# Attention over 8 images: seven images turned by transposing DMAs from fp16 halves instead of fp32 transposes on TensorE

**Trace summary.** The page is one execution under the profiler, slowest core; times in us unless marked ns, Lnnn a source line. Parts: engine busy times, 40 slices in busy tenths (PEclk is TensorE's granted clock), DMA queues, the critical chain, the costliest instruction groups (busy, mean ns, idle before and its releaser), DMA issues.

```text
span 1728.1 us, 27071 instructions
## 1 busy us (share of the span) xinstructions
PE 1703.2 (99%) x8692; PEld 861.7 (50%) x8692; DVE 1037.8 (60%) x1568; ACT 772.6 (45%) x1074; POOL 165.1 (10%) x186
## 2 busy tenths in 40 slices
PE   7989999999999999999999999999999999999998
PEld 4545545545445445445445445455455454454454
DVE  6965655655565565665556656556556555655554
ACT  3544444444444444444444444444444444444442
POOL 3120111100111100111000111001111001000000
PEclk8999999999999999999999999999999999999999
DMA  9444434354344434444434444445343453444443
GB/s 295 86 74 85 83 75 85 73 109 84 74 80 82 104 74 84 85 97 85 84 74 85 103 80 81 76 85 107 75 85 73 85 109 73 80 85 78 104 82 83
DMA packets 552593, 155.58 MB, mean 90 GB/s; under 512 B 532992, under 2 KB 551552, under 8 KB 552576
## 3 DMA queue, kind: packets, MB, share of 16 engines
q1 hardware_dynamic: 552576, 155.36, 45.1%
HBM read 12.71 MB, written 8.39 MB: 12 GB/s over the span
## 4 chain that ended last, share of the span: by engine, by line
PE 95%; DVE 3%; ACT 1%; DMA 0%; issue 0%; SPq 0%; DVEq 0%; ACTq 0%
PE ps L388 38%; PE ps L377 37%; PE ps L352 9%; PE ps L339 9%; PE ps L450 1%; DVE img_max L648 1%; DVE wqk L711 1%; DVE row_max L783 1%; DMA wqk<-in_L_conv_W_qkv_dram 0%; ACT wqk L582 0%; ACT probs L577 0%; PE ps L362 0%; PE ps L295 0%; DVE row_fac L719 0%; DVE q_t L697 0%
## 5 line engine op out<-in xcount | busy, mean ns | idle before, releaser
L377 PE MATMUL ps<-x_turn,q_t 128*128 (+1 forms) x3072 | 704.8, 379 | 0.4 <-issue 0.4
L388 PE MATMUL ps<-probs_t,x_nat 128*128 128x512 f16 x3072 | 704.2, 379 | 0.5 <-DVE y_t L704 0.3
L577 ACT ACTIVATE probs<-ps,exp_bias,exp_scale 128x1024 f32<-128x1024 f32 x256 | 308.2, 1204 | 513.3 <-DVE exp_bias L790 513.3
L377 PEld LDWEIGHTS ps<-x_turn,q_t 128*128 128x128 f16 x3072 | 300.6, 98 | 361.4 <-issue 0.6
L388 PEld LDWEIGHTS ps<-probs_t,x_nat 128*128 (+1 forms) x3072 | 300.4, 98 | 336.9 <-issue 2.2
L711 DVE TENSOR_TENSOR wqk<-probs,wqk 128x1024 f16<-128x1024 f32 x256 | 319.5, 1248 | 233.4 <-ACT wqk L582 233.4
L783 DVE TENSOR_REDUCE row_max<-ps 128x1 f32<-128x1024 f32 x256 | 312.9, 1222 | 169.1 <-PE ps L377 165.4
L582 ACT ACTIVATE wqk<-ps,exp_bias,exp_scale 128x1024 f16<-128x1024 f32 x256 | 306.6, 1198 | 0.0
L539 ACT ACTIVATE q_t<-ps 128x512 f16<-128x512 f32 x128 | 76.4, 597 | 399.8 <-PE ps L339 399.5
L339 PE MATMUL ps<-x_turn,a_w 128*128 (+1 forms) x768 | 190.0, 384 | 7.8 <-DVE q_t L697 6.2
L352 PE MATMUL ps<-m_w,y_t 128*128 (+1 forms) x1488 | 182.7, 273 | 0.0
(11 more groups left out here) (68 smaller groups left out, 328.5 us busy)
## 6 DMA issues: line engine op xcount, KB each, us to landing
x_res<-in_x_dram SPq DMA_DIRECT2D x8, 1024.0 KB, 11.7
out_dram<-x_res SPq DMA_DIRECT2D x16, 512.0 KB, 3.8
probs_t<-wqk SPq DMA_TRANSPOSE x256, 4.2
wqk<-in_L_conv_W_qkv_dram SPq DMA_DIRECT2D x4, 512.0 KB, 6.5
wv<-in_L_conv_W_qkv_dram SPq DMA_DIRECT2D x2, 512.0 KB, 11.0
wo<-in_L_conv_W_out_dram SPq DMA_DIRECT2D x1, 1024.0 KB, 11.3
bias<-in_L_conv_b_out_dram SPq DMA_DIRECT2D x1, 128.0 KB, 9.5
```

Of the source, the lines that this page charges most:

```text
L377: mm = pe.matmul(ps[:, S_BANK + 2 * (t % 2) + j, :], q_t[:, l, c, q0:q0 + P], rhs, start=first, stop=(c == CT - 1 and (l, r) == (1, 0)))
L388: mm = pe.matmul(ps[:, Y_BANK + c, :], lhs, probs_t[:, par_group, r, j, :], start=(j == 0 and (l, r) == (0, 0)), stop=(j == JT - 1 and (l, ...
L577: act.activation(probs[:, t % 2, :], scores_of_tile, ACT.Exp, bias=exp_bias[:, t % 2:t % 2 + 1], scale=exp_scale[:, half:half + 1], accum_ ...
```

**Starting point.**

| What | Value |
|---|---|
| measured time, median of 3 | 1730.75 us |
| span of the profiled execution | 1728.1 us |
| PE busy | 1703.2 us (99%), 8692 instructions |
| VectorE busy | 1037.8 us (60%) |
| ScalarE busy | 772.6 us (45%) |
| GpSimd busy | 165.1 us (10%) |
| DMA queue 1 | 552576 packets, 155.36 MB, 45.1% of 16 engines |
| scores L377 on PE | 704.8 us, x3072 |
| weighted sum L388 on PE | 704.2 us, x3072 |
| quarter transposes L450 on PE | 16.8 us, x112 |

**Reference program.**

```python
# x (8, 32, 32, 256) f32; W_qkv (256, 4*768); W_out (1024, 256); b_out (256)
xf = x.reshape(8, 1024, 256)
qkv = einsum('bnc,cd->bnd', xf, W_qkv).reshape(8, 1024, 4, 768)
q, k, v = split(qkv, 3, axis=-1)
atten = softmax(einsum('bihd,bjhd->bijh', q, k) * 256 ** -0.5, axis=2)
res = einsum('bijh,bjhd->bihd', atten, v).reshape(8, 1024, 1024)
out = einsum('bnd,dc->bnc', res, W_out) + b_out + xf
```

**Change tried.** Image 0 is still turned on PE. For images 1 to 7 SP waits until GpSimd has split the quarter, and issues four transposing DMAs: for each of the two fp16 halves and each of two blocks of 128 rows, `x_nat` (128 x 256) to `x_turn` (128 x 2 x 128). They stand in SP's order after the turn of tile t = 1 of the pair's second half. PE loses the fp32 transposes and waits for the semaphore of the landed DMAs; ScalarE and VectorE lose their evictions; GpSimd no longer waits, after the first pair, for PE to have read `stage`.

```diff
+            def turn_quarter(k, q, par):
+                sp.wait_ge(xn_split, HEADS + k + 1)
+                sp.sem_inc(turns_begun, 1)
+                for i in range(2):
+                    for j in range(QT_TILES):
+                        o = (q * QT_TILES + j) * C
+                        src = x_nat[:, bass.ds(par * (2 * XSIZE) + (i * XSIZE + o), C)]
+                        dst = x_turn[:, bass.ds(par * 2 + i, 1), :, o // CT:o // CT + P].rearrange(
+                            "p a c n -> p (a c) n")
+                        sp.dma_start_transpose(dst, src).then_inc(x_landed, 16)
...
                     for t in range(GT):
+                        if half and t == 2 and prep:
+                            turn_quarter(k, q, par)
                         turn_tile(k, half, t, later)
...
                     if t == 0:
                         pe.wait_ge(q_split, 2 * f + 2)
-                        pe.wait_ge(xt_split, HEADS * (k // HEADS) + 4)
+                        if not later:
+                            pe.wait_ge(xt_split, 4)
+                        elif not half:
+                            pe.wait_ge(x_landed, 64 * k if prep else 64 * (PAIRS - HEADS))
...
-                        if t == 0 and half:
-                            pe.wait_ge(xt_split, HEADS * ((k + 1) // HEADS) + 2)
+                        if t == 0 and half and later:
+                            pe.wait_ge(x_landed, 64 * k if prep else 64 * (PAIRS - HEADS))
...
-                    if prep and half and t == 2:
-                        pe.wait_ge(stage_ready, k + 1)
-                        pe.wait_ge(xt_split, k + HEADS)
-                        if later:
-                            pe.wait_ge(x_scale_ready, 2)
-                        else:
-                            pe.wait_ge(wv_kept, HEADS)
-                        for c in range(CT):
-                            for j in range(QT_TILES):
-                                mm = pe.transpose(ps[:, XT_BANK, c * QUARTER + j * P:c * QUARTER + (j + 1) * P],
-                                                  stage[:, j * C + c * P:j * C + (c + 1) * P], ident[:])
-                        mm.then_inc(x_turned, 1)
...
-                    if prep and half and t == 2:      # ScalarE, and the same on VectorE
-                        xt_quarter(XT_BANK, (((k // HEADS) + 1) % 2) * 2, k % HEADS, k + HEADS + 1)
...
-                pool.wait_ge(x_turned, k + HEADS)
+                if not later:
+                    pool.wait_ge(x_turned, HEADS)
```

**Predicted.** The prediction took the kernel to be bound by TensorE (PE) where the change acts: 1730.75 us less 12.0 us for 28 groups of transposes, evictions and DMAs counting nothing, gave 1718.7, predicted as 1719 us, range 1714 to 1729.

**Outcome.** The kernel now needs 0.97% less time.

The changed kernel takes 1713.26 us (median of 4 runs, 1712.47 to 1714.5) against 1730.32 us of the kernel before in the same comparison: ratio 0.9903, interval 0.9889 to 0.9917, that is 14.4 to 19.2 us less. The direction is the one forecast, but the gain is 17.1 us where 11.7 us were forecast (1730.75 to 1719), and the time lies just under the range of 1714 to 1729.

A forecast was written before the change was run, and what follows sets the result against it.

The forecast's parts named there:

- a group of four at 0.43 us: In PE's stream, each removed group of four fp32 transposes moves the next matmul by 0.43 us; 28 groups give 12.0 us.
- off the path, worth nothing: Removed evictions of the transposed bank on ScalarE and VectorE, 0.60 and 0.69 us a quarter, counted as no gain.
- DMAs off the path: On SP's queue, 28 x 4 added transposing DMAs of 64 KB, 1.8 us an issue, add nothing to the time.
- the third tile's turn go out 1.7 us late and be absorbed: On SP, five issues need 9.0 us against 7.3 us between splits; about 1.7 us late, absorbed as buffer and PE need it later.
- most of a pair to land before anyone reads them: The quarters turned by the small DMAs have most of a pair to land before their first read.
- The way feared for the other side: On SP's queue, small transposes at 4.2 us each: 28 stalls of about 6 us, roughly 1887 us; chance of slower 0.11.

**Why the forecast had the direction right and the gain too small.**

**Main cause, right in kind and nearly in size.** The kernel got faster mainly because the loop lost the fp32 transposes on TensorE (PE): PE has no idle time there, so what is taken from it comes off the end. The prediction put a group of four at 0.43 us, by the shift of the next matmul and not by its busy time of 0.60 us, and counted 28 groups, 12.0 us. In the traces, the stretch from the first output product to the last matmuls is 1617.84 us before and 1606.04 us after, 11.80 us for 27 groups. With the transposes alone put back in those 27 pairs, results unused, the stretch was 1617.83 us again, and the kernel took 1724.91 us against 1713.26 us. The Trainium skill, TensorE: Matmul & The Clock Gate, Part 4: PE-mode transpose, gives about 275 ns for a 128 x 128 bf16 transpose in one kernel's context. The trace agrees as far as a duration goes (273 ns mean, in fp32), but in a group of four one follows the other after 0.43 / 4 = 0.108 us, and a sum over durations would have given 30 us.

**The step that failed: the evictions of the transposed bank on ScalarE and VectorE were called "off the path, worth nothing".** That was read from the chain and the shares of the whole span, and holds for 27 pairs. In pair 0 VectorE and not PE sets the time: it computes maxima, scales and tables one after another, and PE waits 6.2 us for the q_t at their end. In that chain VectorE waited 2.95 us for ScalarE's half of the eviction and then spent 0.69 us on its own: 3.64 us that the change removes, a quarter of the gain. With only pair 0's quarter given to the DMAs the kernel took 1725.18 us, 4.5 us less than before. With only pair 0's quarter left on TensorE it took 1718.18 us, and the step from pair 0's third tile to the first output product was 36.36 us, as before, in place of 32.71. With all transposes kept and VectorE's eviction in pair 0 only moved behind the maximum, it took 1727.06 us in place of 1729.42. PE's own 0.43 us in pair 0 is hidden in that wait, so the sum should have been 27 x 0.43 + 3.64 = 15.3 us, and the forecast 1715.5 us, still 2.2 us above the 1713.26 measured. The spans of the two profiled executions differ by 15.4 us. A second measurement found 15.3 us between the medians, but 16.2 us between executions of like clock.

The Trainium skill says in Perfetto Trace Analysis, Optimization Strategy: "Sometimes, kernels have multiple regimes, where the most-contended engine changes over time." The trace agrees: from 800 to 1000 us PE is busy for all of the 200 us, and from 66 to 104 us before the change for 30.36 of 38 us, most of the rest being the wait for VectorE's q_t.

**The range.** It was drawn around 1719 with only 5 us below, as if every unknown could only cost. The missed term is 3.6 us. Executions of one kernel also differ by 1 to 2 us, in part by how long PE runs at 1.2 GHz between 24 and 36 us (12 matmuls for the queries in 5.00 or 2.75 us), and by their clock three of the first four executions of the changed kernel were short ones. About 1 us of the difference of 17.1 us stays unexplained: it is there between executions of like clock too (16.2 to 16.4 us against the sum of 15.3).

**DMAs off the path: right, for reasons that were half wrong.** The prediction had the third tile's turn go out 1.7 us late and be absorbed. It goes out 1.95 us late, and nobody waits. That the two numbers are near is luck: the five issues took 7.60 us and not 9.0, as an issue of a small DMA takes 1.18 us and not the 1.8 us of a large one, but with the evictions gone the two splits end only 5.65 us apart and not 7.3. The prediction also gave the quarters "most of a pair to land before anyone reads them", and that was wrong. PE waits for each quarter at the first scores of the next pair, two tiles after the issue, and the room is about 2 us. For three quarters of an image the first read comes later than this wait; for the fourth it is these very scores, which begin the next image and read all of it. With every small DMA issued twice, PE waited about 3.6 us in each pair (102.0 us in 28 waits), was 33.0 us busier in the scores after it, at the lower clock, and the kernel took 1851.03 us. The way feared for the other side, a small DMA holding the queue for 4.2 us, does not exist here: the small DMAs follow each other every 1.2 to 1.6 us. The Trainium skill, Perfetto Trace Analysis, What "DMA-bound" means, names the issuing engine's sequencer track, solid with DMA slices, as a bound of its own. The trace with every small DMA issued twice agrees: eight issues fill SP's track from 809.97 to 820.70 us, and PE waits for the last of them.

**What to carry to other kernels.**

Cost a removed instruction by the shift it makes in the next one's start on the engine that sets the time, and ask that of the start-up and the end apart from the loop: an eviction worth nothing 27 times was worth 3.64 us once, as it stood ahead of a serial chain of small steps on VectorE. In such a chain, put the instruction that must wait for another engine behind those that need not, which alone gave 2.4 us. When DMAs replace work on an engine, look for the first wait on their semaphore and for the earliest read of any of their data: here both left about 2 us, not most of a pair.

**What the runs showed of the hardware.**

- A transposing DMA of 64 KB takes SP 1.18 us to issue and lands after 2.3 us; one of 512 KB takes 1.8 us and lands after 4.2 us. Four small ones in a row take 5.69 us of SP, 1.4 us from one to the next.
- An idle gap of PE can cost more than itself: behind one of 3.56 us 12 matmuls took 4.45 in place of 2.75 us, and over 28 such gaps the scores were 33.0 us busier, 1.2 us a gap. With these gaps the mean granted clock of the kernel fell from 0.996 to 0.976.
- Such slow matmuls cost nothing further where PE has slack: in the changed kernel's start-up 12 took 4.28 us after a wait of 1.98 us, but VectorE began the next q_t only at 90.11 us and PE waited for it in any case.
- What a wait costs in clock can differ where the work is the same: the 12 weighted-sum matmuls that follow the wait for q_t took 2.76 us after a wait of 6.22 us (two traces), and 3.92 us after one of 5.18 us (one trace).
